# Gate and up weights transposed on TensorE, u products set between the gate/up products, gate products for two tiles

## What was changed

Four parts. (1) In the start, w_gate and w_up are no longer transposed by DMA: TensorE transposes each quantized f32 group into a PSUM bank, ScalarE copies the high half from there, and VectorE subtracts from there to get the low half; w_down still goes by DMA. The quantization's PSUM work banks go from three to two. (2) In the turns, each f32 product of u stands ahead of one of the twelve 384-column products of the second half of the third gate/up piece. (3) The gate products, and the copy behind them, run at each odd tile for two tiles at once. (4) All engines have new orders in the start and in the turns; among them, `pe_row_T` runs in the turn of tile u-1 and not of u-2.

```diff
-        xT = [sb(f"xT{i}", [P, EC, P]) for i in range(8)]
-        cT = [sb(f"cT{i}", [P, EC, P]) for i in range(8)]
+        xT = sb("xT", [P, 8, EC, P])
+        cT = sb("cT", [P, 8, EC, P])
...
+        def w_tr(m, b):
+            return (bank[2], DOWN)[(m * NG + b) % 2][:, :].rearrange("p (c n) -> p c n", c=EC)
+        def w_dst(half, m, b):
+            return (wgT, wuT)[m][half][:, :, b * P:(b + 1) * P]
...
         def pe_gu(e, t, n):
...
+            rider = t.back(-2)
             for c in range(EC):
                 hi, lo = xqT[t.parity][:, c, :], xqT[t.parity][:, EC + c, :]
                 first, last = c == 0, c == EC - 1
...
+                for k, (o, x, w) in enumerate(((g, hi, wgT[0]), (y, hi, wuT[0]), (g, hi, wgT[1]), (y, hi, wuT[1]), (g, lo, wgT[0]), (y, lo, wuT[0]))):
+                    if n == 2 and c >= 2 and t.has(2) and rider.live(NT):
+                        pe_u_part(e, rider, 6 * (c - 2) + k)
+                    i = e.matmul(o[:, 0:width], x, w[:, c, n0:n0 + width], start=first and k < 2, stop=last and k >= 4)
...
         def pe_gate_mm(e, t):
+            if t.slot % 2 == 1:
...
+                for part, src in enumerate((xT, cT)):
+                    for c in range(EC):
+                        i = e.matmul(GP[32 * c:32 * (c + 1), :].rearrange("p (t s) -> p t s", t=2), gT[:, part * EC + c, :],
+                                     src[:, t.slot - 1:t.slot + 1, c, :], start=(part == 0), stop=(part == 1))
...
+        def pe_w_tr(e, m, b):
+            n = m * NG + b
+            e.wait_ge(S_["const"], 2)
+            e.wait_ge(S_["w_qs"], n + 1)
+            if n >= 2:
+                e.wait_ge(S_["w_lo"], n - 1)
+            for c in range(EC):
+                i = e.transpose(w_tr(m, b)[:, c, :], group(m, b)[:, c * P:(c + 1) * P], ident[:, :])
+            i.then_inc(S_["w_tr"], 1)
...
         def pe_turn(e, u):
...
-            if t2.live(NT):
-                pe_row_T(e, t2)
...
-            if t6.live(NT):
-                pe_u(e, t6)
...
+            if t1.live(NT):
+                pe_row_T(e, t1)
             if t5.live(NT):
                 pe_qk(e, t5)
...
         def act_w_hi(e, m, b):
+            if m < 2:
+                e.wait_ge(S_["w_tr"], m * NG + b + 1)
+                e.copy(w_dst(0, m, b), w_tr(m, b)).then_inc(S_["w_hi"], 1)
...
         def dve_w_lo(e, m, b):
+            if m < 2:
+                e.tensor_tensor(w_dst(1, m, b), w_tr(m, b), w_dst(0, m, b), ALU.subtract).then_inc(S_["w_lo"], 1)
```

More of the change, by code:

```diff
@@ L59, in dma, with pairs @@
         return 16 * ((self.first - back) // ring + 1)
+    def pairs(self, back=0):
+        return (self.first - back) // 2 + 1
     def quads(self, back=0):
@@ L193, in wzp @@
         def wzp(n):
-            return wz[n % 4] if not in_psum(n) else bank[n % 3][:, :] if n < 2 * NG else DOWN[:, :]
+            return wz[n % 4] if not in_psum(n) else bank[n % 2][:, :] if n < 2 * NG else DOWN[:, :]
+        def w_tr(m, b):
+            return (bank[2], DOWN)[(m * NG + b) % 2][:, :].rearrange("p (c n) -> p c n", c=EC)
+        def w_dst(half, m, b):
+            return (wgT, wuT)[m][half][:, :, b * P:(b + 1) * P]
         def group(m, b):
@@ L221, in pair @@
             return bank[b], bank[b + 1]
-        GP = R2[:, 0:P]
-        G = R2[0:3 * QR, P:2 * P]
-        RT = R2[:, 2 * P:3 * P]
+        GP = R2[:, 0:2 * P]
+        G = R2[0:3 * QR, 2 * P:3 * P]
+        RT = R2[:, 3 * P:4 * P]
         WROW = bank[3][:, 0:P]
@@ L290, in sp_hqT @@
                 for i in range(4):
-                    e.wait_ge(s_wtr[i], 32 * len(range(i, 3 * NG, 4)))
+                    e.wait_ge(s_wtr[i], 32 * len(range(i, NG, 4)))
             e.wait_ge(s_h_lo[n], t.done())
@@ L358, in sp_w_in, with sp_w_T @@
             e.dma_start(dst, W_SRC[m](b)).then_inc(s_wl[m % 2][b * WL[m % 2] // NG], 16)
-        def sp_w_T(e, m, b):
-            n = m * NG + b
-            e.wait_ge(S_["w_lo"], n + 1)
+        def sp_w_T(e, b):
+            e.wait_ge(S_["w_lo"], 2 * NG + b + 1)
             for half in range(2):
-                dst = wdT[half][:, b, :].rearrange("p (j q) -> p j q", j=EC) if m == 2 else (wgT, wuT)[m][half][:, :, b * P:(b + 1) * P]
-                e.dma_start_transpose(dst, wsp[n % 4][:, half, :]).then_inc(s_wtr[n % 4], 16)
+                e.dma_start_transpose(wdT[half][:, b, :].rearrange("p (j q) -> p j q", j=EC), wsp[b % 4][:, half, :]).then_inc(s_wtr[b % 4], 16)
         def sp_g_in(e):
@@ L380, in sp_turn @@
             t0 = Tile(u)
-            t1 = Tile(u - 1)
+            t2 = Tile(u - 2)
             t5 = Tile(u - 5)
             t6 = Tile(u - 6)
-            t7 = Tile(u - 7)
+            t8 = Tile(u - 8)
             t9 = Tile(u - 9)
             t11 = Tile(u - 11)
+            if t8.live(NT):
+                sp_xqT(e, t8)
+            if t6.live(NT):
+                sp_wb_in(e, t6)
+            if t11.live(NT):
+                sp_stored(e, t11)
+            if t6.live(NT):
+                sp_cn_in(e, t6)
             if t0.live(NT):
-                sp_c_in(e, t0)
                 sp_x_in(e, t0)
@@ L391, in sp_turn @@
                 sp_hqT(e, t9, 0)
+            if t2.live(NT):
+                sp_rows_out(e, t2)
+            if t6.live(NT):
+                sp_x1_in(e, t6)
+            if t9.live(NT):
+                sp_hqT(e, t9, 1)
             if t5.live(NT):
@@ L411, in sp_start @@
-        def sp_start(e):
[L412 to L426, removed]
@@ L447, in pe_gu @@
                 e.wait_ge(S_["w_pw"], 12)
-                for i in range(4):
-                    e.wait_ge(s_wtr[i], 32 * len(range(i, 2 * NG, 4)))
-            n0, w = PIECES[n]
+                e.wait_ge(S_["w_lo"], 2 * NG)
+            n0, width = PIECES[n]
             g, y = pair(t, n)
@@ L482, in pe_qk @@
                     r = slice(par * DH, (par + 1) * DH)
-                    i = e.matmul((R0, R1)[par][:, c * P:(c + 1) * P], cT[t.slot][r, c, :], xT[t.slot][r, c, :], start=True, stop=True)
+                    i = e.matmul((R0, R1)[par][:, c * P:(c + 1) * P], cT[r, t.slot, c, :], xT[r, t.slot, c, :], start=True, stop=True)
             i.then_inc(S_["qk"], 1)
@@ L510, in pe_gate_mm @@
         def pe_gate_mm(e, t):
[L511 to L525, removed]
+            if t.slot % 2 == 1:
+                if t.at_start(1):
+                    e.wait_ge(S_["gT"], 1)
+                e.wait_ge(S_["xT"], t.done())
+                e.wait_ge(S_["cT"], t.done())
+                if t.has(3):
+                    e.wait_ge(S_["gpart"], t.pairs(2))
+                if t.slot % 4 == 1 and t.has(5):
+                    e.wait_ge(S_["cols"], t.quads(4))
+                if t.has(6):
+                    e.wait_ge(s_uc[0], t.done(6))
+                for part, src in enumerate((xT, cT)):
+                    for c in range(EC):
+                        i = e.matmul(GP[32 * c:32 * (c + 1), :].rearrange("p (t s) -> p t s", t=2), gT[:, part * EC + c, :],
+                                     src[:, t.slot - 1:t.slot + 1, c, :], start=(part == 0), stop=(part == 1))
+                i.then_inc(S_["gate_mm"], 1)
         def pe_pick_mm(e, t):
@@ L539, in pe_u_part @@
             if k == 0:
+                if later.live(NT + 1) and later.slot % 4 == 0 and later.has(4):
+                    e.wait_ge(S_["cols"], later.quads(4))
                 if later.live(NT):
                     e.wait_ge(S_["xT"], later.done())
-                    e.wait_ge(S_["gpart"], later.done())
+                    if later.has(1):
+                        e.wait_ge(S_["gpart"], later.pairs() if later.slot % 2 == 1 else later.pairs(1))
                     if later.slot % 4 == 3:
@@ L762, in act_gpart @@
         def act_gpart(e, t):
-            if t.at_start(0):
-                e.wait_ge(S_["g_in"], 16 * 13)
-            e.wait_ge(S_["gate_mm"], t.done())
-            if t.has(4):
-                e.wait_ge(S_["pick_mm"], t.back(t.slot % 4 + 1).quads())
-            e.activation(gpart[:, t.slot % 4, :], GP, ACT.Identity, bias=gbias[:, :]).then_inc(S_["gpart"], 1)
+            if t.slot % 2 == 1:
+                if t.at_start(1):
+                    e.wait_ge(S_["g_in"], 16 * 13)
+                e.wait_ge(S_["gate_mm"], t.pairs())
+                if t.has(4):
+                    e.wait_ge(S_["pick_mm"], t.back(t.slot % 4 + 1).quads())
+                k = t.slot % 4 - 1
+                e.activation(gpart[:, k:k + 2, :].rearrange("p t s -> p (t s)"), GP, ACT.Identity, bias=gbias[:, :]).then_inc(S_["gpart"], 1)
         def act_ln1_sum(e, t):
@@ L880, in act_w_z @@
             e.wait_ge(S_["w_xn"], n + 1)
-            if n >= 3 and n != 2 * NG:
-                e.wait_ge(S_["w_q"], n - (2 if m < 2 else 1 if in_psum(n) else 3))
+            if n == 2 * NG:
+                e.wait_ge(S_["w_lo"], n)
+            elif n >= 2:
+                e.wait_ge(S_["w_q"], n - (3 if m == 2 and not in_psum(n) else 1))
             if not in_psum(n):
@@ L890, in act_w_hi @@
```

(167 more changed lines are left out.)

283 lines of the change are left out of this document (121 added, 162 removed).

## The program it belongs to

```python
log_D = where(ltr, cumsum(log_sigmoid(fg))[s] - cumsum(log_sigmoid(fg))[t] + ig[t], -inf)
C = (q @ k.T / 8) * exp(log_D - max_log_D)
h = (C / (maximum(abs(sum(C)), exp(-max_log_D)) + 1e-6)) @ v     # then a norm per head
x = x + h_norm
...
def fp4_linear(x, w):            # w_gate, w_up: 1408 x 512; w_down: 512 x 1408
    return einsum('bsk,nk->bsn', fp4_quant_dequant(x), fp4_quant_dequant(w))
h = silu(fp4_linear(xn, w_gate)) * fp4_linear(xn, w_up)
x = x + fp4_linear(h, w_down)
```

## Where the time went without the edit

| what | value |
|---|---|
| median of 3 runs | 1950.31 us (1944.0 to 1952.88) |
| profiled execution, its own time | 1953.31 us |
| its span | 1951.6 us |
| TensorE busy | 1816.1 us (93%), 12,001 products |
| VectorE, ScalarE, GpSimd busy | 74%, 74%, 60% |
| data moved by DMA | 217.85 MB |
| mean granted clock of TensorE | 0.975 of 2.4 GHz |

### One profiled run, no edit

The page is one execution under the profiler, slowest core; times in us unless marked ns, Lnnn a source line. Parts: engine busy times, 40 slices in busy tenths (PEclk is TensorE's granted clock), DMA queues, the critical chain, the costliest instruction groups (busy, mean ns, idle before and its releaser), DMA issues. The chain is left out here.

```text
span 1951.6 us, 38217 instructions
## 1 busy us (share of the span) xinstructions
PE 1816.1 (93%) x12001; PEld 1030.1 (53%) x12001; DVE 1442.0 (74%) x3213; ACT 1451.3 (74%) x2990; POOL 1169.3 (60%) x1189
## 2 busy tenths in 40 slices
PE   2348999999999999999999999999999999999997
PEld 1234455555555555555555555555555555555553
DVE  8788777777776777777777777777767777778874
ACT  5767677787777777877877778777777777776663
POOL 7675556656566566656565665656566656656653
PEclk9758999999999999999999999999999999999999
DMA  6845444444344444544444444444444544443433
GB/s 197 183 108 104 100 103 116 117 112 107 113 115 114 102 116 102 114 110 121 103 110 113 114 111 109 115 112 114 106 114 113 116 102 117 101 102 96 101 69 72
DMA packets 366346, 217.85 MB, mean 112 GB/s; under 512 B 299168, under 2 KB 305824, under 8 KB 366144
## 3 DMA queue, kind: packets, MB, share of 16 engines
q1 hardware_dynamic: 366144, 215.40, 45.0%
HBM read 126.45 MB, written 17.30 MB: 74 GB/s over the span
## 5 line engine op out<-in xcount | busy, mean ns | idle before, releaser
L1029 POOL TENSOR_TENSOR stage<-stage,hs 128x512 f32<-128x512 f32 (+1 forms) x192 | 224.2, 1168 | 434.5 <-DVE stage L1237 430.1
L462 PE MATMUL bank<-wgTh,xqT 128*128 128x512 f16 (+1 forms) x768 | 279.3, 364 | 16.4 <-DMA xqT<-xqs 10.0
L463 PE MATMUL bank<-wuTh,xqT 128*128 128x512 f16 (+1 forms) x768 | 278.6, 363 | 0.0
L464 PE MATMUL bank<-wgTl,xqT 128*128 128x512 f16 (+1 forms) x768 | 278.3, 362 | 0.0
L466 PE MATMUL bank<-wgTh,xqT 128*128 128x512 f16 (+1 forms) x768 | 278.2, 362 | 0.0
L465 PE MATMUL bank<-wuTl,xqT 128*128 128x512 f16 (+1 forms) x768 | 278.2, 362 | 0.0
L467 PE MATMUL bank<-wuTh,xqT 128*128 128x512 f16 (+1 forms) x768 | 278.1, 362 | 0.0
L586 PE MATMUL bank<-wdTh,work 128*128 128x512 f16 x704 | 268.9, 382 | 8.8 <-DMA work<-stage 8.8
L587 PE MATMUL bank<-wdTl,work 128*128 128x512 f16 x704 | 267.6, 380 | 0.0
L588 PE MATMUL bank<-wdTh,work 128*128 128x512 f16 x704 | 267.4, 380 | 0.0
L1291 DVE TENSOR_TENSOR stage<-stage 128x512 f16<-128x512 f32 (+1 forms) x192 | 157.2, 819 | 101.7 <-ACT stage L712 101.6
(11 more groups left out here) (191 smaller groups left out, 4237.8 us busy)
## 6 DMA issues: line engine op xcount, KB each, us to landing
mb<-max_dram SPq DMA_DIRECT2D x64, 512.0 KB, 4.0
xb<-in_x_dram SPq DMA_DIRECT2D x64, 256.0 KB, 2.9
cf<-in_ctx_dram SPq DMA_DIRECT2D x64, 256.0 KB, 2.7
cn<-in_ctx_dram SPq DMA_DIRECT2D x64, 256.0 KB, 3.0
x<-in_x_dram SPq DMA_DIRECT2D x64, 256.0 KB, 3.3
wb<-warp_dram SPq DMA_DIRECT2D x128, 128.0 KB, 2.9
out_dram<-ob SPq DMA_DIRECT2D x64, 256.0 KB, 3.3
work<-stage SPq DMA_TRANSPOSE x192, 3.1
```

The costliest lines, as they stand in the source:

```text
L462: e.matmul(g[:, 0:w], hi, wgT[0][:, c, n0:n0 + w], start=first, stop=False)
L463: e.matmul(y[:, 0:w], hi, wuT[0][:, c, n0:n0 + w], start=first, stop=False)
L464: e.matmul(g[:, 0:w], hi, wgT[1][:, c, n0:n0 + w], start=False, stop=False)
L1029: e.tensor_tensor(blocks(hx[:, n0:n0 + w]), blocks(hx[:, n0:n0 + w]), per_block(hs2[:, n0 // BLOCK:(n0 + w) // BLOCK]), ALU.mult).then_inc ...
```

## Measured

The kernel now needs 1.5% less time.

| | before | after |
|---|---|---|
| median | 1947.45 us | 1918.41 us |
| range of the runs | 1944.0 to 1952.88 us | 1914.83 to 1919.79 us |
| span of the profiled execution | 1951.6 us | 1918.1 us |

The ratio is 0.985, with an interval of 0.982 to 0.988: 29 us faster. In a second comparison, beside other runs of the kernel before, it was 0.983 (0.981 to 0.984). The median before is here that of four runs; the prediction started from 1950 us, the median of the first three.

A forecast was written before the change was run, and what follows sets the result against it. The prediction took TensorE, busy 493 of 500 us in the steady stretch, to bound the kernel. Gains of 36 (products of u), 6 (gate products) and 5 us (start) sum to 47 us, 1950 to 1903 us, range 1868 to 1936 us.

The forecast's parts named there:

- TensorE sets the pace: Steady stretch: TensorE is busy 493 of 500 us, VectorE, ScalarE and GpSimd below 80%, so TensorE's stream per tile counts.
- The products of u, 0.6 us per tile, 36 us: Turns: spacing u hides two thirds of 0.86 us read as uncovered weight loads, 0.6 us on 60 tiles, 36 us.
- TensorE hardly waits, so no new wait: Turns: TensorE hardly waits and other engines have slack, so waits from earlier u and gate rows were held unlikely.
- The rival: Turns: late operands of u make TensorE wait up to 1.95 us on 60 tiles, 117 us, giving 2020 us; slower: 0.08.
- The gate products, 0.1 us per tile, 6 us: Turns: two tiles at once pay the non-streaming part once, about 0.1 us per tile, 6 us over 64 tiles.
- The start, 5 us: Start: 22 subtractions from PSUM save 0.25 us each, 44 DMA transposes go; less TensorE transposes and longer chains, 5 us.

## Review

### Why the prediction was right in its direction and too high in its gain

The prediction was 1903 us, 47 us off the time before, with a range of 1868 to 1936 us. The measured time is 1918.41 us, 29 us off. The range holds it; the sum doesn't. Two of its terms were too high and one too low, and new waits of 8.5 us in the turns were left out. That it came within 15 us (1918 against 1903) is in part luck: the start gave 10 us more than was counted, and so covered a part of what the rest fell short.

**TensorE sets the pace: right.** It was busy 493 of 500 us in the steady stretch before and 494 after. With only the four order steps and the spacing, a common turn got shorter by what the stream had lost, 0.39 us of 27.48.

**The products of u, 0.6 us per tile, 36 us: the step that failed.** The prediction read 0.86 us of the block as weight loads that short products don't cover, and took two thirds of it as gained, without a row for that share. In the traces the twelve products went from 2.62 to 2.24 us per tile, and from 157.6 to 134.1 us in 61 turns: 0.38 us, less than half. An f32 product is two records, each with its own load, and in the trace a load starts together with the record ahead of it and runs beside it. Behind a record of 65 columns about 0.055 us of it stay open; behind one of 130 columns, or an f16 product of 384, nothing that the rows show. In the block 15 of the 24 records stand behind one of 65 columns (15 x 0.055 = 0.83 us of the 0.86), spaced 8 still do, the second records of the products of 65 columns; the 7 that are gone make 0.385 us. With the products in pairs, four more such records per tile, u took 147.5 us in the 61 turns, 0.22 us more per tile than spaced, which is 4 x 0.055 us. There a product of 65 columns took 0.17 us behind one of 130 and 0.23 us behind one of 65, so it is the length of the record ahead that counts and not its type. The Trainium skill, "TensorE: Matmul & The Clock Gate", section "LDWEIGHTS (loading the stationary operand)", gives a load as the number of columns over 1.2 in ns, 107 ns for 128. With half of 0.11 us for the streaming of 65 columns that makes an estimate of 0.16 us for a spaced f32 product of 65 columns; the trace agrees, 0.16 to 0.17 us.

**TensorE hardly waits, so no new wait: the cost left out.** The prediction had a rival in which the operands of u come too late at their new, earlier place. With the spacing alone TensorE stood there for 6 us in all. What spacing moves is the other side of the interleave: the third gate/up piece ends 2.2 us later in the turn, its SiLU stands waiting, and behind the SiLU hang the in-order steps that feed the next turn. With the spacing alone, in the old orders, the kernel took 2007 us against 1958: 49 us slower, 46 us of waits for the transposed input of the next tile. With four steps of ScalarE and VectorE taken ahead, two of them ahead of that SiLU and its product, the same spacing gave 1929 us against 1955. The rival had its wait after all in these two runs, 6 us of the 117 it had priced, and none in the kernel after. In the kernel after, the new orders let most of that chain pass, but not all: with u back in a block TensorE waited 11 us less in the turns, so of the 23 us that spacing took out of the stream about half reached the time. Undoing it cost 0.5%, about 10 us.

**The gate products, 0.1 us per tile, 6 us: about half.** Over 61 turns they went from 32.6 to 29.1 us, 0.06 us per tile. The slip is in the sum: what two tiles now pay once is the 0.1 us beside the streaming, so one tile saves half of it, 0.05 us, 3 us for 64 tiles. It was not tried alone.

**The start, 5 us: too low, measured 14.7 us.** The subtractions did save what was said, 947 to 680 ns, 0.27 us on 22 of them, but not because a read from PSUM is quicker. Of the 33 in the kernel before, the 13 that began with no GpSimd operation at work took 0.62 to 0.69 us as well; the other 20 took up to 1.63 us. In the kernel after, 20 of the 22 that read PSUM began beside a GpSimd operation, and none took over 0.69 us. And this saving was taken for nearly the whole gain, while the 44 DMA transposes were named without a price. With the DMA transposes put back alone, the first gate/up product came 10.5 us later and the time rose by 0.5%, about 10 us. With them the DMA engines were busy for 0.74 of the time from 50 to 100 us, against 0.30 without them, and each holds the queue that issues all loads for 1.2 to 1.3 us.

**The main cause of the outcome.** Of the 29 to 32 us (ratios 0.985 and 0.983), about 10 us are the spacing of u and about 10 us the transposes of w_gate and w_up on TensorE, each shown by undoing it alone (0.988 in place of 0.983; in the traces 10.5 us more in the 61 turns, and a first gate/up product 10.5 us later). The rest belongs to the new orders and the gate products. With u back in a block, the 61 turns still took 9.8 us less than before: 3.5 us of it in the gate products, 2.8 us in the gate/up products, 2.4 us in waits. The start keeps 4.2 of its 14.7 us with the DMA transposes back. That orders alone can be worth that much is shown by four moved steps in the kernel before (0.994, 11 us), but which of the new orders do it here was not separated. The orders do more than add their share: without them the spacing is a loss.

### What to carry to other kernels

When short products are slipped between long ones, count the weight loads record by record, and for each look at the record ahead of it. Here one of 130 columns or more hid the load, one of 65 left 0.055 us open, so a spaced f32 product of 65 columns still pays for its second record. Then ask what now ends later, not only what starts earlier: the host product's own consumers slip by the length of what was slipped in, and every step that stands behind them in an in-order engine or queue slips too (here 2.2 us, and 49 us of the whole). Before moving a step ahead to cure a wait, follow the queue to its head; the step with the wait may be second in line, and moving it alone made things 34 us worse here.

### What the runs showed of the hardware

VectorE's busy share rose from 74% to 81% with the same number of instructions, 112 us more. For two thirds of that the traces show the cause: an operation of VectorE on two SBUF inputs can take twice as long when a GpSimd operation has begun just ahead of it. The kernel before has the same pair of operations in either order. First VectorE, then GpSimd, both from their timelines:

```profile
1041.22 0.68 DVE L1299 SCALAR_TENSOR_TENSOR xn<-xz,xn 128x512 f32<-128x512 bf16 x1
1069.25 1.27 DVE L1299 SCALAR_TENSOR_TENSOR xn<-xz,xn 128x512 f32<-128x512 bf16 x1 [0.20 <-ACT xz L738]
```

```profile
1041.38 1.22 POOL L1029 TENSOR_TENSOR stage<-stage,hs 128x384 f32<-128x384 f32 x1 [1.42 <-DVE stage L1237]
1069.13 0.84 POOL L1029 TENSOR_TENSOR stage<-stage,hs 128x384 f32<-128x384 f32 x1 [1.43 <-DVE stage L1237]
```

At 1041 VectorE began 0.16 us ahead: it took 0.68 us and GpSimd 1.22 us. At 1069 GpSimd began 0.12 us ahead: it took 0.84 us and VectorE 1.27 us, until 0.55 us behind GpSimd's end. In the whole trace it is 0.68 us for 48 of these operations that began ahead of GpSimd's, and 1.27 us for 14 that began behind. A longer case is in the kernel after, again VectorE and then GpSimd:

```profile
1000.74 1.53 DVE L1257 SCALAR_TENSOR_TENSOR stage<-work,stage 128x512 f32<-128x512 bf16 x1
```

```profile
1000.24 1.49 POOL L1107 TENSOR_TENSOR stage<-stage,hinv 128x512 f32<-128x512 f32 x1
```

Here too VectorE ended 0.54 us behind GpSimd's end, at 1002.27; with no GpSimd operation beside it the same operation takes 0.67 us. The Trainium skill, "SBUF — State Buffer", section "Who interferes with whom", has a VectorE instruction with two SBUF inputs contend with a GpSimd instruction that reads SBUF, over a shared pair of ports that only one of them holds at a time, and the order of issue decide who blocks; the trace agrees with that here. The new orders put more of these operations right behind a GpSimd operation: 56 at L1257 in place of none in the kernel before, which took 47 us more on its line, and 25 us more on the line of the first pair. What that cost in time was not tried; TensorE and not VectorE sets the pace.
